# Expert output added into the result by scatter, weight preparation over two tiles, an earlier transposition

**Profiler page.** How to read it: one execution, slowest core, us unless ns; L and a number is a source line. 1 busy time by engine, 2 the same in 40 slices (tenths; PEclk the granted TensorE clock), 3 DMA queues, 4 the chain that set the end, 5 groups by cost and what they waited for, 6 DMA issues and landing times. The chain is left out here.

```text
span 1187.4 us, 22513 instructions
## 1 busy us (share of the span) xinstructions
PE 934.9 (79%) x6666; PEld 747.5 (63%) x6666; DVE 743.9 (63%) x2272; ACT 613.2 (52%) x1348; POOL 323.3 (27%) x325
## 2 busy tenths in 40 slices
PE   5696997988979979899897505889888889999900
PEld 2264665755756657566675404778788888889900
DVE  3785775776667767577675305666656576665538
ACT  2284775775757757588675003443434435344422
POOL 1020223224132242232214020434525254432100
PEclk9898998999999989899999555999999999999955
DMA  6658545665467554674641137344141413212257
GB/s 210 119 85 194 109 98 126 124 124 138 94 124 151 114 135 85 133 164 91 140 85 36 50 118 240 127 141 127 60 159 36 158 58 107 76 39 87 80 174 259
DMA packets 89240, 141.73 MB, mean 119 GB/s; under 512 B 11220, under 2 KB 56533, under 8 KB 87246
## 3 DMA queue, kind: packets, MB, share of 16 engines
q1 hardware_dynamic: 76334, 116.99, 40.9%
q0 software_dynamic: 6432, 17.64, 4.1%
q10 hardware_dynamic: 6400, 6.31, 1.7%
HBM read 93.80 MB, written 47.10 MB: 119 GB/s over the span
## 5 line engine op out<-in xcount | busy, mean ns | idle before, releaser
L621 ACT ACTIVATE probs<-s_bank,neg_max 128x512 f32<-128x512 f32 (+3 forms) x512 | 254.9, 540 | 113.2 <-DVE neg_max L902 106.6
L902 DVE CUSTOM_DVE_ANT_0 s_bank<-s_bank,bias_w 128x512 f32<-128x512 f32 (+3 forms) x512 | 241.2, 511 | 42.6 <-PE s_bank L456 30.5
L477 PE MATMUL t_bank<-ident,probs 128*128 128x128 f32 x1280 | 214.1, 283 | 16.8 <-DVE probs_t L911 9.2
L456 PE MATMUL s_bank<-k_st,q_st 128*128 128x512 f32 (+3 forms) x512 | 175.7, 386 | 48.7 <-DMA k_st<-qk_d 22.5
L1222 PE MATMUL h_bank<-x_hi,w_hi 128*128 128x256 f32 x560 | 166.9, 298 | 29.2 <-DVE x_lo L1346 27.7
L477 PEld LDWEIGHTS t_bank<-ident,probs 128*128 128x128 f32 x1280 | 148.9, 145 | 51.3 <-issue 16.1
L1285 ACT ACTIVATE silu<-h_bank,b 128x256 f32<-128x256 f32 x140 | 66.4, 475 | 197.1 <-PE h_bank L1222 196.4
L1222 PE MATMUL h_bank<-x_lo,w_hi 128*128 128x256 f32 x560 | 164.5, 294 | 0.0
L1222 PE MATMUL h_bank<-x_hi,w_lo 128*128 128x256 f32 x560 | 164.2, 293 | 0.0
L630 ACT COPY probs_t<-t_bank 128x512 f32<-128x512 f32 (+1 forms) x256 | 124.0, 484 | 62.6 <-PE t_bank L477 62.5
L456 PEld LDWEIGHTS s_bank<-k_st,q_st 128*128 128x128 f32 x512 | 90.6, 198 | 96.2 <-ACT probs L621 56.9
(11 more groups left out here) (188 smaller groups left out, 1561.5 us busy)
## 6 DMA issues: line engine op xcount, KB each, us to landing
q_st<-qk_d SPq DMA_DIRECT2D x128, 128.0 KB, 4.6
k_st<-qk_d SPq DMA_DIRECT2D x128, 128.0 KB, 4.5
raw<-in_w_all SPq DMA_DIRECT2D x8, 1536.0 KB, 9.9
tile_in<-rows_d SPq DMA_DIRECT2D x36, 258.0 KB
qk_d<-part_hi SPq DMA_DIRECT2D x32, 256.0 KB, 5.7
qk_d<-part_lo SPq DMA_DIRECT2D x32, 256.0 KB, 5.9
y<-y_d SPq DMA_DIRECT2D x16, 512.0 KB, 7.9
low_raw<-in_low_all SPq DMA_DIRECT2D x8, 864.0 KB, 6.1
```

The costliest lines, as they stand in the source:

```text
L456: mm = pe.matmul(s_bank[n % 4][:, col:col + w], q_st[m][:, hl, j * P:(j + 1) * P], k_st[m][:, hl // 2, 0:w], start=True, stop=True)
L477: mm = pe.transpose(t_bank[n % 2][:, col:col + P], probs[h % 4][:, src:src + P], k.ident[:])
L621: nc.scalar.activation(probs[i % 4][:, P_AT[j]:P_AT[j] + w], s_bank[(3 * i + slot) % 4][:, col:col + w], ACT.Exp, bias=neg_max[:, i % 4, j ...
L902: v.tensor_tensor_reduce(s, s, k.bias_w[:, i, T - w:T], -1.0, BIG, ALU.add, ALU.min, neg_max[:, i % 4, j:j + 1]).then_inc(biased, 1)
```

**Old kernel.**

| quantity | value |
|---|---|
| median of three runs | 1187.12 us |
| profiled execution's own time | 1189.12 us |
| its span, first to last instruction | 1187.4 us |
| TensorE matmul busy | 934.9 us (79%) |
| VectorE busy | 743.9 us (63%) |
| ScalarE busy | 613.2 us (52%) |
| GpSimd busy | 323.3 us (27%) |
| mean granted TensorE clock | 0.907 |
| first matmul of the first layer | 728.1 us |
| last start of one | 1126.7 us |
| first load of `combine` | 1141.8 us |

**Reference program.**

```python
h = layernorm(x) * (1 + ca) + sa
x = x + ga * attention(h)            # 16 heads, causal, relative bias
h = layernorm(x) * (1 + cb) + sb
scores = softmax(h @ Wg.T)
w, idx = top_k(scores, 2);  w = w / w.sum(-1)
gates = (one_hot(idx, 8) * w[..., None]).sum(1)        # per token and expert
h1 = h @ W1[e].T + (h @ A1[e].T) @ B1[e].T + b1[e]     # rank 16 beside W1
h3 = h @ W3[e].T + (h @ A3[e].T) @ B3[e].T + b3[e]
g  = silu(h1) * h3
y[e] = g @ W2[e].T + (g @ A2[e].T) @ B2[e].T + b2[e]
x = x + gb * sum_e gates[:, e] * y[e]
```

**Patch.** The output tensor gets 512 rows more, for padding, and serves as the accumulator: attention stores x1 straight into it, and the experts add to it with an accumulating indirect DMA. Every scattered row now carries 521 numbers: 256 channels, the token number, eight gates and a copy of gb. GpSimd loads the last 265 for each tile, multiplies gb by the gate of the expert, multiplies the tile's output by that and scatters with addition. The metadata of the next tile is loaded after the additions of the tile before have landed. `combine` is gone, and so are the loads of x1 and gb among the experts.

The next expert's six weight blocks are prepared three in each of its predecessor's first two tiles; an expert has at least three tiles. Weights are loaded block by block. The low-rank parts are split once, by GpSimd in the first batch of attention, and stored to `low_d`. The next tile's rows are transposed between the second and third quarter of the first layer, and ScalarE takes their high part before the last `g_hi`.

```diff
 # attention, SyncE: residual of a batch
+                for tt in range(TT):
+                    sp.dma_start(rows[:, tt:tt + 1, ROW - C:ROW], mod_d[bass.ds(p, 1), 3 * C:4 * C].partition_broadcast(P)
+                                 ).then_inc(xr_in, 16)
...
-                sp.dma_start(x1_d[p].rearrange("(t p) c -> p t c", p=P), x1[:]).then_inc(x1_kept, 16)
+                sp.dma_start(out[bass.ds(p * T, T), :].rearrange("(t p) c -> p t c", p=P), x1[:]).then_inc(x1_kept, 16)
 # attention, GpSimd, first batch
+            def set_pads():
+                g.memset(rows[:], 0.0).then_inc(pads_set, 1)
...
+                pool.dma_start(pad_d.rearrange("(u p) c -> p u c", p=P), rows[:, 0:2, :]).then_inc(preset_in, 16)
...
+            def cut_low(n, first, width, at_high, at_low):
+                flat = rows[:].rearrange("p t c -> p (t c)")
+                given, high = flat[:, 0:width], flat[:, 2 * HID:2 * HID + width]
+                pool.dma_start(given, low_all[:, first:first + width]).then_inc(low_raw_in, 16)
+                pool.wait_ge(low_raw_in, 16 * (n + 1))
+                g.tensor_copy(high.bitcast(F32R), given).then_inc(low_cut, 1)
+                pool.wait_ge(low_cut, 2 * n + 1)
+                g.tensor_tensor(given.bitcast(F32R), given, high, ALU.subtract).then_inc(low_cut, 1)
...
 # attention, GpSimd, after each batch
-                g.tensor_copy(rows[:, :, C + 1], idxf[:, 0, :]).then_inc(rows_named, 1)
+                g.tensor_tensor(weighed_gates[:], chosen[:].rearrange("p n t e -> p (n t) e"),
+                                gates[:].rearrange("p n t -> p (n t)").unsqueeze(2).to_broadcast([P, 2 * TT, E]), ALU.mult
+                                ).then_inc(gates_set, 1)
+                pool.wait_ge(gates_set, p + 1)
+                g.tensor_tensor(rows[:, :, C + 1:C + 1 + E], weighed_gates[:, 0:TT, :], weighed_gates[:, TT:2 * TT, :], ALU.add
+                                ).then_inc(rows_named, 1)
 # experts, SyncE: padding behind each expert's rows
-                sp.dma_start(rows_d[bass.ds(last + e * REGION, FT), :].rearrange("(u p) c -> p u c", p=P), k.padding[:]
-                             ).then_inc(padded, 16)
+                sp.dma_start(rows_d[bass.ds(last + e * REGION, FT), :], pad_d).then_inc(padded, 16)
 # experts, TensorE tile
-                    if folds:
-                        fold(e + 1, m)
-                pe.wait_ge(rows_in, 16 * g + 32)
-                turn()
+                    if m < len(folds):
+                        fold(e + 1, folds[m])
+                    if m == 1:
+                        pe.wait_ge(rows_in, 16 * g + 32)
+                        turn()
...
-                    if folds and m % 2 == 1:
-                        fold(e + 1, 4 + m // 2)
...
-                tile(e, base[e], e + 1 < E)
-                with pe.Fori(1, n[e]) as i:
-                    tile(e, base[e] + i, False)
+                for part in range(2):
+                    tile(e, base[e] + part, fold_range(part) if e + 1 < E else ())
+                with pe.Fori(2, n[e]) as i:
+                    tile(e, base[e] + i, ())
 # experts, ScalarE tile, in the loop over m
+                    else:
+                        take_high(g + 1)
                     if m:
...
-                        if splits:
-                            split_high(e + 1, m - 1)
-                take_high(g + 1)
-                if splits:
-                    split_high(e + 1, 4)
-                    split_high(e + 1, 5)
+                        if m - 1 < len(splits):
+                            split_high(e + 1, splits[m - 1])
 # experts, VectorE tile, after the loop over m
-                dve.wait_ge(y_gone, g + 1)
-                dve.wait_ge(names_taken, g + 2)
-                v.tensor_scalar(second[:], names[:, :, 1], float(e), float(B * T), ALU.not_equal, ALU.mult
-                                ).then_inc(second_done, 1)
-                dve.wait_ge(second_done, g + 1)
-                v.tensor_tensor(goal[:], second[:], names[:, :, 0], ALU.add).then_inc(goal_set, 1)
                 take_low(g + 1)
...
                 dve.wait_ge(y_ready, g + 2)
+                dve.wait_ge(y_scaled, g + 1)
                 for u in range(2):
-                    ins = v.tensor_tensor(y_sb[:, u, :], yb[u][:, 0:C], b2_rows[:, e, :], ALU.add)
+                    ins = v.tensor_tensor(y_mid[:, u, :], yb[u][:, 0:C], b2_rows[:, e, :], ALU.add)
                 ins.then_inc(y_read, 1)
 # experts, GpSimd
+            def tile(e, t, first_row, splits, very_first=False):
+                if not very_first:
+                    pool.wait_ge(y_kept, 32 * t)
+                    pool.nop(nofuse=True)
+                load_meta(first_row)
+                for j in splits:
+                    ins = split_low(e + 1, j)
+                    if j == 5:
+                        ins.then_inc(split_done, 1)
+                pool.wait_ge(meta_in, 16 * t + 16)
+                pool.nop(nofuse=True)
+                for u in range(2):
+                    ins = g.tensor_scalar(tile_m[:, u, 1 + E:META], tile_m[:, u, 1 + E:META], tile_m[:, u, 1 + e:2 + e], None, ALU.mult)
+                ins.then_inc(scale_set, 1)
+                pool.wait_ge(scale_set, t + 1)
+                pool.wait_ge(y_read, t + 2)
+                pool.nop(nofuse=True)
+                g.tensor_tensor(y_sb[:], y_mid[:], tile_m[:, :, 1 + E:META], ALU.mult).then_inc(y_scaled, 1)
+                pool.wait_ge(y_scaled, t + 2)
+                pool.nop(nofuse=True)
                 for u in range(2):
-                    g.indirect_dma_start(y_d, bass.IndirectOffsetOnAxis(ap=goal[:, u:u + 1].bitcast(U32), axis=0),
-                                         y_sb[:, u, :], None).then_inc(y_kept, 16)
-                pool.wait_ge(y_kept, 32 * t + 32)
-                pool.sem_inc(y_gone, 1)
+                    g.indirect_dma_start(out, bass.IndirectOffsetOnAxis(ap=tile_m[:, u, 0:1].bitcast(U32), axis=0),
+                                         y_sb[:, u, :], None, compute_op=ALU.add).then_inc(y_kept, 16)
```

More of the change, by code:

```diff
@@ L50 @@
 BIG = 3e38
-LOWROWS = 3 * 32
+LOWROWS = 3 * R
+META = 1 + E + C
+ROW = C + META
+LEAST = 3
 ACOLS = 2 * C + HID
@@ L66 @@
 NEAR = 2 * P
+LOW_PARTS = [(0, ACOLS, (0, 1), 2), (ACOLS, 2 * HID, (0, 2), 1), (ACOLS + 2 * HID, C, (0, 2), 1)]
 STEPS = H
@@ L198, in attention @@
         mod_row = sb("mod_row", [P, 3, C])
-        rows = sb("rows", [P, TT, C + 2])
+        rows = sb("rows", [P, TT, ROW])
         h2 = rows[:, :, 0:C]
@@ L218, in attention @@
         slot_b = sb("slot_b", [P, 2 * TT], I32)
+        weighed_gates = sb("weighed_gates", [P, 2 * TT, E])
+        tokens = sb("tokens", [P, B, TT], I32)
         wm_rows = probs_t[:, 4:6, 0:2 * C * 2].rearrange("p k (n c) -> p k n c", c=C)
@@ L248, in attention @@
             sem(n) for n in ("x_in", "xr_in", "x1_kept", "scattered", "preset_in"))
+        pads_set, low_raw_in, low_cut, low_out, gates_set = (
+            sem(n) for n in ("pads_set", "low_raw_in", "low_cut", "low_out", "gates_set"))
         hankel_in = [sem(f"hankel_in{i}") for i in range(4)]
@@ L272, in attention @@
                              "gap_done", "exp_done", "den_done", "g1_done", "g2_done"))
-        weighed, slot_f_done, slot_done, kept = (sem(n) for n in ("weighed", "slot_f_done", "slot_done", "kept"))
+        weighed, slot_f_done, slot_done = (sem(n) for n in ("weighed", "slot_f_done", "slot_done"))
         def nth_part(kind, b, name):
@@ L661, in body @@
                     turned, part = transposed_head(kind, b, i), values_part(kind, b, i - 1)
[L663 to L667, removed]
                     if kind != "end":
@@ L867, in _ @@
                                    ).then_inc(rows_step, 1)
[L868 to L871, removed]
             def modulate(n):
@@ L969, in set_mod_b @@
                 g.tensor_copy(mod_b[:].unsqueeze(3), k.mod_c[:, :, :, bass.ds(b, 1)]).then_inc(mod_b_set, 1)
+            def set_pads():
+                g.memset(rows[:], 0.0).then_inc(pads_set, 1)
+                pool.wait_ge(pads_set, 1)
+                pool.wait_ge(iotas, 4)
+                g.tensor_copy(rows[:, :, C:C + 1].bitcast(I32), pad_i[:].unsqueeze(2)).then_inc(pads_set, 1)
+                pool.wait_ge(pads_set, 2)
+                pool.dma_start(pad_d.rearrange("(u p) c -> p u c", p=P), rows[:, 0:2, :]).then_inc(preset_in, 16)
+                pool.dma_start(out[B * T:B * T + 2 * FT, :].rearrange("(u p) c -> p u c", p=P), rows[:, :, 0:C]
+                               ).then_inc(preset_in, 16)
+                for e in range(E):
+                    for n in range(1, LEAST):
+                        at = e * REGION + n * FT
+                        pool.dma_start(rows_d[at:at + FT, :].rearrange("(u p) c -> p u c", p=P), rows[:, 2:4, :]
+                                       ).then_inc(preset_in, 16)
+                pool.wait_ge(preset_in, 16 * (2 + E * (LEAST - 1)))
```

(141 more changed lines are left out.)

155 lines of the change are left out of this document (29 added, 126 removed).

**Forecast.** The prediction took GpSimd's closed loop per tile to pace the experts instead of TensorE: 1187 - 46 (combine) + 23 (GpSimd's loop) = 1164, stated as 1162 us, with the 27.7 us gain hidden; range 1112 to 1228 us.

**After the run.** Change in run time: +10.0%.

The kernel became slower: 1308.88 us median of four runs (1303.08 to 1314.04) against 1189.69 us in four runs of the kernel before (1184.15 to 1193.82), a ratio of 1.1004 with a 95% interval of 1.0935 to 1.1073. The profiled execution's span grew from 1187.4 to 1312.4 us, by 125.0 us. The combine stage of the earlier trace rows is gone, so no row answers to it: the span ends 5.5 us after the issue of the last addition.

The account below looks back on a forecast made before the run.

Parts of the forecast that it names:

- the ring: GpSimd's closed loop in every expert tile: 431 us against 408 us now, so 23 us lost.
- GpSimd becomes the pacer: Expert stage: next metadata loads only after the previous accumulation landed, so GpSimd paces instead of TensorE; 23 us lost.
- A plain tile takes 11.5 us: Expert tiles on GpSimd: 21 at 11.5 us, 14 with three subtractions at about 13.5 us, together 431 us.
- the rival: Expert tiles: accumulating lands 2 to 3 us later than storing, end about 1230 us; slower by over 1% given 0.23.
- The 27.7 us in which TensorE waits for the low part of its input (x_lo): Experts: earlier transposition and spread weight preparation remove this wait, but the 27.7 us gain is hidden beneath GpSimd's pace.
- The stage ahead of the experts loses 3 us and gains as much: Ahead of experts: doubled scatter rows, more loads, wider padding cost perhaps 3 us; earlier low-rank parts return about as much.
- The combine's removal gives 46 us: Combine stage after the experts: removing its loading, mixing and storing takes 46 us off.

**Why the prediction was wrong.**

Forecast were 1162 us, in a range of 1112 to 1228 us, and faster; measured were 1309 us.

**The main cause** is a closed ring on GpSimd that became the pacer of the experts: load a tile's metadata (token numbers, gates, gb), scale gb, multiply, scatter twice with addition, wait until these land, and only then load the next metadata. With only GpSimd's order changed, and two small buffers to allow it, so that metadata load, scalings and weight subtractions no longer wait for the additions to land, the kernel took 1184.26 us instead of 1308.88 us. That is 125 us; the change had lost 119 us. The interval between tiles, over all 35, was 11.33 us before, 15.41 us after, and with the ring opened 11.55 us. Even so the opened ring only comes to 0.9917 of the kernel before: its end is 46.9 us shorter, but its first scatter of expert output comes 34.8 us later and the 34 intervals take 7.5 us more.

Point by point:

- *GpSimd becomes the pacer, through a loop closed by loading metadata after the additions have landed.* Right: VectorE waits 211.3 us for GpSimd, GpSimd 0.7 us for the tile's output.
- *A plain tile takes 11.5 us, one with three subtractions of weights 13.5 us, 431 us for the 35 tiles against 408 us.* This step failed: the period of the ring was mis-sized. An undisturbed plain tile takes 13.9 us. The two issues were put at 2.2 us, as measured for plain stores, and take 3.53 us; landing at 2.0 us takes 2.96 us; the metadata's at 2.0 us takes 2.71 us; small gaps, 0.5 us in the sum, take 1.0 us. Scalings (1.84 for 2.4 us), multiply (1.09 for 1.4 us) and the metadata's issue (0.79 for 1.0 us) were rated too high. No term stood for GpSimd's transfers meeting others: the plain tiles average 15.2 us, those with subtractions 15.7 us. First to last tile it is 523.9 us, before 385.2 us: a loss of 139 us, for which 23 us had stood in the sum.
- *If accumulating lands 2 to 3 us later, all tiles slow and the kernel ends near 1230 us.* The right kind of way, named as the rival and rated too low. The landing is only 0.8 us longer in a tile near the end, 1.0 us on average. With the additions replaced by plain stores the kernel took 1237.6 us in one run, 71 us less: 2.0 us in a tile, of which 1.2 us are issue. So even without accumulation the ring loses against the kernel before. The rival's own sum was off, too: 2 to 3 us in 35 tiles on top of 1164 us make 1234 to 1269 us, and the range ended at 1228 us.
- *The 27.7 us in which TensorE waits for the low part of its input (x_lo) go, but stay hidden beneath GpSimd's pace.* Right: the wait is gone and gave nothing. What wasn't foreseen is that the earlier transposition costs. It lets SyncE load the next rows earlier, and 19 of 34 such loads are issued within 1.2 us of a tile's second addition. With the transposition put back the kernel took 1292.6 us; with it left in place and only the row load held back until metadata had landed, 1293.2 us. So 16 us of the outcome are SyncE's loads meeting GpSimd's transfers in a ring that shows every delay, not work on TensorE. Which of the two transfers gains differs: with the transposition put back GpSimd waits 13.3 us less for the additions and 5.7 us less for metadata, with the row load held back 5.8 and 17.0 us. With the ring opened the transposition's place made no difference (1184.3 and 1184.4 us).
- *The stage ahead of the experts loses 3 us and gains as much.* This step failed as well; the 3 us were worked out from no row. It lost 26.2 us. Of these 5.5 us are the gb loads of the last batch, which the sum with x waited for through a shared semaphore: with a semaphore of their own, and the low-rank split left out, that sum starts 4.6 us instead of 10.1 us after the residual load. Another 10.5 us lie between the last batch's scatters and the first matmul of the experts' first layer, where rows are now twice as long and padding is copied within device memory. The other 10 us build up from the first batch on, where padding stores fill the transfer engines and one wait of TensorE grows from 6.2 to 16.0 us. By how much each part counts was not separated.
- *The combine's removal gives 46 us.* Right: 46.6 us.

The measured span adds up as 1187.4 + 26.2 (ahead of the experts) + 6.7 (to the first scatter of expert output) + 138.7 (the ring) - 46.6 (the combine) = 1312.4 us. The forecast's error is nearly all in two terms, the ring by 116 us and the stretch ahead of it by 26 us.

The Trainium skill, "DMA: Bandwidth & Descriptors", section "Anatomy of one DMA — SWDGE (gpsimd) path", gives a transfer issued by GpSimd a fixed 2.0 us and its bytes at 436 GB/s. By that the 271 KB of metadata, one term of the ring, would take an estimated 2.6 us. The trace has 2.71 us from the end of the issue, but 3.50 us from its start, and the page counts the setup into its fixed part.

**What to carry to other kernels.**

When a stage hands an engine a new sequence for each tile, close the ring on paper. If each tile starts with a load that waits until the tile before has landed, all issues and landings add up to one period. Hold that period against the pacer's, not the busy time (GpSimd was busy 38% of the span). Where the result must land before the next addition, overlap everything else with that landing; here that took a new order and two small buffers, and was worth 125 us. And a row of a plain store is no price for an accumulating one: round such a term up, and look which other transfers an earlier step will set going on top of it.

**What the runs showed of the hardware.**

- Of two indirect scatters of 128 rows of 1 KB, GpSimd was occupied for 1.08 and 0.96 us with stores and for 1.65 and 1.58 us with additions; the landing after the second issue was 2.18 us with stores and 2.96 us with additions.
- The Trainium skill, "DMA: Bandwidth & Descriptors", section "Rules for kernel authors", says that an accumulating transfer reads its destination and writes it later, so that another one on the same bytes has to wait for its semaphore. Every kernel here that adds keeps that wait; the opened ring shows that it can be overlapped down to 0.45 us in a plain tile.
- After the change, row loads of 256 KB issued by SyncE within 1.2 us of a second addition went with landings of 3.8 us on average, against 3.15 us for the other tiles. With the row loads held back until metadata had landed, the waits for metadata fell by 17.0 us and those for the additions by 5.8 us. The five landings of 4.6 to 5.8 us that were left are those that a weight block and three low-rank loads meet.
- GpSimd's scalings and subtractions are slower in the opened ring: 1.49 us for a 128x256 scaling on average against 0.96 us, 1.67 us for a 128x512 subtraction against 1.29 us. In a tile near 1109 us the scaling starts before the second addition's issue ends (1109.31 us, with the issue running from 1108.28 to 1109.85 us). The cause was not tested.
